# Row tables, bf16 parts of y, window checks and a clearing wait, moved within the first two stages of a graph network kernel

### What is the reference?

```python
deg = segment_sum(ones_like(src), dst, num_segments=n)
deg_inv_sqrt = where(deg > 0, deg ** (-0.5), 0)
msg = (deg_inv_sqrt[src] * deg_inv_sqrt[dst])[:, None] * x[src]
x = layernorm(x + relu(segment_sum(msg, dst, num_segments=n)))
# second layer, on the same edges
g = edge_attr_64 @ Wg.T
h = softplus(x); u = softplus(h @ Wi.T + bi)
u = u + segment_sum(softplus(h[dst] @ Wj.T + bj) * g, src, num_segments=n)
for k in range(3):
    u = u + softplus(softplus(u) @ res_W1[k].T + res_b1[k]) @ res_W2[k].T + res_b2[k]
x = layernorm(x + gate * h + softplus(u) @ Wv.T + bv)
```

### Which lines change?

In the first stage the four splitting instructions move from behind the degree products to the time around the subtractions of `reach_b`, destination rows first, with a semaphore for each load; the 16 products of `slot_tile` move in between the groups of span counts. In the second stage the low parts move from POOL to DVE, a copy of `firsts_ps` from DVE to ACT, the subtraction in the first 1476 columns is left out with its check (another check, on `places`, and the flag of the first stage stand for it), and all checks and places go behind the seven slices. In the third stage DVE waits for the cleared sums ahead of the first addition rather than ahead of the first round.

```diff
-                    sp.dma_start(rows_i[:, 0, :], ins["src_row"]).then_inc(rows_in, 16)
-                    sp.dma_start(rows_i[:, 1, :], ins["dst_row"]).then_inc(rows_in, 16)
+                    sp.dma_start(rows_i[:, 1, :], ins["dst_row"]).then_inc(rows_in[1], 16)
+                    sp.dma_start(rows_i[:, 0, :], ins["src_row"]).then_inc(rows_in[0], 16)
...
+                    def split_row(s_, n):
+                        if n:
+                            dve.wait_ge(parts_made, n)
+                        if n % 2 == 0:
+                            dve.wait_ge(rows_in[s_], 16)
+                            if n:
+                                dve.wait_ge(rows_made, n - 1)
+                            dve.tensor_scalar(part_i, rows_i[:, s_, :], 7, None, ALU.arith_shift_right
+                                              ).then_inc(parts_made, 1)
+                        else:
+                            dve.tensor_scalar(rows_i[:, s_, :], rows_i[:, s_, :], 127, None, ALU.bitwise_and
+                                              ).then_inc(parts_made, 1)
+                    split_row(1, 0)
                     for q in range(STEPS_F):
                         at, to = q * STEP, min((q + 1) * STEP, TT)
                         dve.wait_ge(firsts_made, q + 1)
                         dve.tensor_tensor(reach_b[:, at:to], dst_f[:, at:to], firsts_ps[:, q % 2, 0:to - at],
                                           ALU.subtract).then_inc(reached, 1)
+                        if q == 0:
+                            split_row(1, 1)
+                    split_row(0, 2)
+                    split_row(0, 3)
...
-                    dve.wait_ge(noded, 1)
+                    dve.wait_ge(noded, CS - 2)
...
-                    dve.wait_ge(rows_in, 32)
-                    for s_ in range(2):
-                        if s_:
-                            dve.wait_ge(rows_made, 1)
-                        dve.tensor_scalar(part_i, rows_i[:, s_, :], 7, None, ALU.arith_shift_right).then_inc(parts_made, 1)
-                        dve.wait_ge(parts_made, 2 * s_ + 1)
-                        dve.tensor_scalar(rows_i[:, s_, :], rows_i[:, s_, :], 127, None, ALU.bitwise_and
-                                          ).then_inc(parts_made, 1)
...
-                    for s_ in range(2):
-                        act.wait_ge(parts_made, 2 * s_ + 1)
+                    for n, s_ in enumerate((1, 0)):
+                        act.wait_ge(parts_made, 2 * n + 1)
                         act.copy(rows_b[:, 0, s_, :], part_i).then_inc(rows_made, 1)
-                        act.wait_ge(parts_made, 2 * s_ + 2)
+                        act.wait_ge(parts_made, 2 * n + 2)
                         act.copy(rows_b[:, 1, s_, :], rows_i[:, s_, :]).then_inc(rows_made, 1)
...
-                    pe.wait_ge(slots_made, CTILES)
                     firsts = dst_f[0:1, :].rearrange("p (c k) -> p c k", k=CTILES)
-                    for k in range(CTILES):
-                        m = pe.matmul(node_ps[:, 0:CGROUPS],
-                                      slot_tile[:, k, :, :, :].rearrange("p n r t -> p (n r t)"),
-                                      firsts[:, :, k], start=k == 0, stop=k == CTILES - 1)
-                    m.then_inc(noded, 1)
+                    def slot_nodes(many):
+                        for k in many:
+                            m = pe.matmul(node_ps[:, 0:CGROUPS],
+                                          slot_tile[:, k, :, :, :].rearrange("p n r t -> p (n r t)"),
+                                          firsts[:, :, k], start=k == 0, stop=k == CTILES - 1)
+                        m.then_inc(noded, 1)
...
                         m.then_inc(hots_used, 1)
+                        if k == 0:
+                            pe.wait_ge(slots_made, CTILES)
+                        if k < CS - 2:
+                            slot_nodes(range(k * CTILES // (CS - 2), (k + 1) * CTILES // (CS - 2)))
...
-                            sp.wait_ge(windowed, 2)
-                            sp.dma_start(win_tab, dst_f[:, TD:TT]).then_inc(tables_out, 16)
+                            sp.wait_ge(windowed, 1)
+                            sp.dma_start(win_tab, gathered[:, :]).then_inc(tables_out, 16)
...
-                    for k in range(SLICES):
-                        part = slice(k * ST, (k + 1) * ST)
-                        pool.wait_ge(mid_made, k + 1)
-                        pool.tensor_tensor(yb[:, part, 2, :], conv_sums[:, part, :], yb[:, part, 1, :], ALU.subtract
-                                           ).then_inc(low_made, 1)
...
+                    def parts_low(k):
+                        part = slice(k * ST, (k + 1) * ST)
+                        dve.wait_ge(mid_made, k + 1)
+                        dve.tensor_tensor(yb[:, part, 2, :], conv_sums[:, part, :], yb[:, part, 1, :], ALU.subtract
+                                          ).then_inc(low_made, 1)
                     def take_bases():
                         dve.wait_ge(base_made, 1)
                         dve.memset(base[:, 0, KC:GC], 0.0)
                         dve.tensor_copy(base[:, 0, 0:KC], base_ps[:, 0, 0:KC])
                         dve.tensor_copy(base[:, 1, :], base_ps[:, 1, :]).then_inc(based, 1)
                         dve.tensor_copy(chunk_base[:, :], chunk_ps[:, 0:CH]).then_inc(based, 1)
+                    def make_keys():
                         dve.wait_ge(ends_cast, 2)
                         dve.scalar_tensor_tensor(out=key, in0=key, scalar=float(SPAN), in1=reach_b[:, 0:TD], op0=ALU.mult,
                                                  op1=ALU.add).then_inc(key_made, 1)
+                    def window_rounds():
+                        dve.wait_ge(based, 1)
+                        windows = dst_f[:, TD:TT].rearrange("p (c t) -> p c t", t=GT_)
+                        dve.tensor_tensor(gathered[:, :].rearrange("p (c t) -> p c t", t=GT_), windows,
+                                          base[:, 1, :].unsqueeze(2).to_broadcast([P, GC, GT_]), ALU.subtract
+                                          ).then_inc(windowed, 1)
                     def window_chunks():
-                        dve.wait_ge(firsts_made, 1)
-                        dve.tensor_copy(firsts[:, :], firsts_ps[:, 0:TD])
                         dve.wait_ge(based, 2)
                         dve.tensor_copy(base_i[:, :], chunk_base[0:1, :])
                         dve.tensor_scalar(base_p[:, :], chunk_base[:, :], part_p[:, 0:1], None, ALU.add)
@@ -670,39 +696,6 @@
                                           chunk_base[:, 0:CFULL].unsqueeze(2).to_broadcast([P, CFULL, CT]), ALU.subtract)
                         dve.tensor_scalar(in_window[:, CFULL * CT:TT], dst_f[:, CFULL * CT:TT], chunk_base[:, CH - 1:CH],
                                           None, ALU.subtract).then_inc(windowed, 1)
...
-                    def window_rounds():
-                        dve.wait_ge(windowed, 1)
-                        for side, tiles, width, many in ((0, dst_f[:, 0:TD], DT, KC), (1, dst_f[:, TD:TT], GT_, GC)):
-                            windows = tiles.rearrange("p (c t) -> p c t", t=width)
-                            m = dve.tensor_tensor(windows, windows, base[:, side, 0:many].unsqueeze(2
-                                                  ).to_broadcast([P, many, width]), ALU.subtract)
...
-                    def check_windows():
-                        dve.wait_ge(windowed, 2)
-                        dve.tensor_reduce(reach[:, 0:1], dst_f[:, :], mybir.AxisListType.X, ALU.min)
-                        dve.tensor_reduce(reach[:, 3:4], dst_f[:, :], mybir.AxisListType.X, ALU.max).then_inc(reached, 1)
-                    def check_chunks():
-                        dve.tensor_reduce(reach[:, 2:3], in_window[:, 0:TT], mybir.AxisListType.X, ALU.min)
-                        dve.tensor_reduce(reach[:, 5:6], in_window[:, 0:TT], mybir.AxisListType.X, ALU.max
-                                          ).then_inc(reached, 1)
-                    def check_reach():
-                        dve.tensor_reduce(reach[:, 1:2], reach_b[:, 0:TD], mybir.AxisListType.X, ALU.min)
-                        dve.tensor_reduce(reach[:, 4:5], reach_b[:, 0:TD], mybir.AxisListType.X, ALU.max
-                                          ).then_inc(reached, 1)
-                        dve.wait_ge(reached, 3)
-                        dve.tensor_scalar(within[:, 0:3], reach[:, 0:3], 0.0, None, ALU.is_ge)
-                        dve.tensor_scalar(within[:, 3:4], reach[:, 3:4], float(P), None, ALU.is_lt)
-                        dve.tensor_scalar(within[:, 4:5], reach[:, 4:5], float(SPAN), None, ALU.is_lt)
-                        dve.tensor_scalar(within[:, 5:6], reach[:, 5:6], float(P), None, ALU.is_lt).then_inc(reached, 1)
-                        dve.wait_ge(reached, 4)
-                        dve.tensor_tensor(both[:, :], within[:, 0:3], within[:, 3:6], ALU.mult).then_inc(reached, 1)
```

(80 more changed lines are left out.)

### Where does the old version spend its time?

One profiled execution on the slowest core, in us unless ns is written; L12 is line 12 of the kernel. 1 busy time (PEld: TensorE's weight loads), 2 busy tenths in 40 slices (PEclk: granted clock), 3 DMA queues, 4 the chain that ended last, 5 costly groups with the idle time before them and its releaser, 6 DMA issues. The chain is left out here.

```text
span 7333.7 us, 154628 instructions
## 1 busy us (share of the span) xinstructions
PE 6510.7 (89%) x40083; PEld 4724.5 (64%) x40083; DVE 5247.4 (72%) x20986; ACT 2411.5 (33%) x4536; POOL 4849.5 (66%) x4885
## 2 busy tenths in 40 slices
PE   2899999999998689999999999999999999998755
PEld 2566666666665366666777777777777777777633
DVE  7788888888887755555666667766676666776687
ACT  2555555555554422121111111211111111210154
POOL 3777777777775157777777777777777777773000
PEclk5899999999998666667898989998998988998887
DMA  4444444444444422223555445554554454555511
GB/s 141 145 135 120 134 122 133 131 125 135 120 135 120 148 88 81 80 81 106 143 146 143 140 141 144 149 147 134 143 144 143 135 149 141 144 146 185 171 56 37
DMA packets 557740, 946.02 MB, mean 129 GB/s; under 512 B 152813, under 2 KB 351722, under 8 KB 556938
## 3 DMA queue, kind: packets, MB, share of 16 engines
q1 hardware_dynamic: 378154, 574.21, 28.5%
q0 software_dynamic: 179296, 369.11, 16.1%
HBM read 576.33 MB, written 359.99 MB: 128 GB/s over the span
## 5 line engine op out<-in xcount | busy, mean ns | idle before, releaser
L1917 POOL DMA_INDIRECT sorted_rows<-p_out,p_sidx x3128 | 3125.4, 999 | 976.6 <-issue 934.4
L1173 POOL DMA_INDIRECT wgot<-y_parts,widx x1650 | 1600.7, 970 | 540.0 <-issue 513.8
L1255 PE MATMUL wdense_ps<-yb,wcounts 128*128 128x384 bf16 x8036 | 1651.9, 326 | 0.9 <-issue 0.9
L1400 ACT CAST wcounts<-wcounts_ps 128x686 bf16<-128x686 f32 x1476 | 1246.9, 845 | 895.6 <-PE wcounts_ps L1209 872.8
L1969 PE MATMUL p_back_ps<-p_back_hot,p_back 128*128 128x128 f32 x8000 | 1099.1, 296 | 36.2 <-DVE p_back_hot L2079 34.6
L2044 DVE TENSOR_SCALAR p_hot<-p_ends_ps,p_wbase 128x512 f32<-128x512 f32 x782 | 585.1, 748 | 737.3 <-PE p_ends_ps L1945 709.5
L1255 PEld LDWEIGHTS wdense_ps<-yb,wcounts 128*128 128x128 bf16 x8036 | 786.3, 98 | 458.2 <-issue 2.0
L1969 PEld LDWEIGHTS p_back_ps<-p_back_hot,p_back 128*128 128x128 f32 x8000 | 1008.8, 205 | 99.7 <-DVE p_back_hot L2079 45.6
L1953 PE MATMUL p_filt_ps<-p_wg,p_attr 64*128 64x128 f32 x6256 | 1058.2, 318 | 0.0
L1962 PE MATMUL p_values_ps<-p_window,p_hot 128*128 128x128 f32 x6256 | 1023.8, 315 | 0.0
L1953 PEld LDWEIGHTS p_filt_ps<-p_wg,p_attr 64*128 64x128 f32 x6256 | 889.6, 216 | 199.5 <-issue 197.9
(11 more groups left out here) (238 smaller groups left out, 5991.0 us busy)
## 6 DMA issues: line engine op xcount, KB each, us to landing
p_back<-sorted_rows SPq DMA_DIRECT2D x500, 516.0 KB
p_attr<-in_attr_t SPq DMA_DIRECT2D x782, 128.0 KB
sorted_rows<-zeros SPq DMA_DIRECT2D x39, 2515.5 KB
sorted_rows<-p_out,p_sidx POOLq DMA_INDIRECT x3128
wgot<-y_parts,widx POOLq DMA_INDIRECT x1650
p_rows<-rows_tab SPq DMA_DIRECT2D x782, 2.0 KB
y_parts<-yb SPq DMA_DIRECT2D x7, 1344.0 KB, 5.7
p_window_in<-v_tab SPq DMA_DIRECT2D x131, 64.0 KB
```

Source lines behind the costliest of these rows:

```text
L1173: pool.indirect_dma_start(out=got[:, par, t, :], out_offset=None, in_=y_parts, in_offset=bass.IndirectOffsetOnAxis(ap=idx[:, par, t:t + 1] ...
L1255: m = pe.matmul(sums_ps[:, par, 0:3 * P], counts[:, at, :], yb[:, at, :, :].rearrange("p n f -> p (n f)"), start=at == 0, stop=at == 2 * Y ...
L1400: act.copy(counts[:, half * YH:(half + 1) * YH, 2 * j * SPAN:(2 * j + 2) * SPAN].rearrange("p b (t d) -> p t b d", d=SPAN), counts_ps[:, b ...
L1917: pool.indirect_dma_start(out=sorted_rows, out_offset=bass.IndirectOffsetOnAxis(ap=sidx[:, g, k:k + 1], axis=0), in_=rows[:, g, k, :], in_ ...
```

### How long did it take before?

| what | value |
|---|---|
| time, median of 3 runs | 7333.51 us (7331.99 to 7339.17) |
| the profiled execution's own time | 7335.46 us |
| its span | 7333.7 us |
| busy in the span: PE, DVE, ACT, POOL | 89%, 72%, 33%, 66% |
| PE busy, 260 to 2890 us (third stage) | 2473.09 of 2630 us |
| first stage: splitting the row ends, DVE | 4 instructions, 1.78 to 1.80 us each, from 75.78 us on |
| first stage: the same, casts on ACT | 4 instructions, 2.81 us each, the last from 85.74 us on |
| first stage: DMA of `in_src_row`, then of `in_dst_row` | issued at 1.25 and 1.72 us, landing after 10.1 and 13.4 us |
| second stage: low parts on POOL | 13.87 us for the first three, later ones 3.58 to 3.79 us |
| second stage: reductions for the checks, DVE | 3.40 us over 3136 elements, 1.67 us over 1476 |
| third stage: clearing of `conv_sums` by DMA | 6400 KB, issued at 191.89 us |

### What happened to the run time?

Change in run time: -0.53%.

The changed kernel took 7292.59 us (median of 4 runs, 7284.81 to 7298.72) against 7332.75 us for the kernel before (4 runs, 7327.7 to 7339.17). The ratio is 0.9947 with a 95% interval of 0.9934 to 0.9959: 40 us less, with some 9 us of doubt either way. The profiled execution took 7284.81 us and its span is 7282.9 us, so this trace lies at the quick end of the runs. The two spans differ by 50.8 us, but 12.0 us of that lie behind the last addition of the third stage (4992.2 us before, 4980.2 changed), in a part that took 4995.1 us in a second trace of the changed kernel.

A forecast was written before the change was run, and what follows sets the result against it. The prediction took three places in line before the long rounds, whose savings come off the whole time: 16 + 11 + 13 = 40 us off 7333.5, giving 7294 us, range 7280 to 7312.

The forecast's parts named there:

- 16 us forecast: First stage: storing the row tables earlier lets it end soon after the degree products, saving about 16 us.
- the charge for splits and spread slot products: First stage: 2 us charged for DVE's early splits and for slot products between counts, where TensorE becomes the slower side.
- The 2.5 us allowed: End of the first stage: copies and barrier after the degree products, some 2.5 us.
- 11 us forecast: Second stage, bounded by DVE: 22 - 14 + 8 - 5, about 11 us saved.
- 22 us of stretch and idle time: Second stage: all of DVE's stretch beside POOL's low parts and its idle time, put at 22 us to save.
- 14 us of added work: Second stage: DVE takes over seven low parts at 2.0 us each, 14 us against the saving.
- 8 us saved: Second stage: DVE loses about 8 us of checks, copy and subtraction.
- 5 us of waiting for ACT: Second stage: DVE waits about 5 us for ACT in the last slices, against the saving.
- 13 us forecast: Third stage: without DVE's 18.61 us wait for cleared conv_sums, 13 us saved despite lower clock and clearing DMA.
- The lower clock that it named: Third stage: TensorE starts its first round at once, but at its lower clock; no separate size given.
- way to a slower end: Loads stuck behind clearing, stage two's DVE chain serialized with ACT, costly clock change in rounds: near 7352 us; slower 0.02.

### Why was the prediction right, and where its steps differ?

The main cause of the 40 us is that three holdups ahead of the 82 long rounds of the third stage became shorter, and the rounds took nothing of that back: the first stage's wait for the storing of the row tables (14.9 us less), the time in which DVE (VectorE) stood behind POOL (GpSimd) in the second stage (11.5 us less, net of the work that DVE took over), and DVE's wait for the cleared sums in the third (12.6 us less). Up to the last addition of the third stage the changed kernel is 38.8 us ahead (2341.5 against 2302.7 us), and 36.5 us in a second trace.

**First stage, 16 us forecast, 14.9 measured.** The forecast said that the barrier waited for the storing of the row tables. With the splits alone put back behind the degree products, the second stage started at 97.99 us instead of 83.98, and its time was 7319.89 us, a ratio of 0.9972 to the kernel before instead of 0.9947. So the slot products spread between the counts were not the gain. The term that was sized too low is the charge for splits and spread slot products: 2 us were allowed, and the last degree product ended 3.0 us later. The 2.5 us allowed from that product to the next stage were 2.54.

**Second stage, 11 us forecast, 11.5 measured.** The forecast was that DVE is better off doing the low parts itself for 2 us each than standing behind POOL's. With the low parts alone put back on POOL the stage took 91.06 us instead of 79.92, practically the 91.39 of before. DVE instructions of 0.17 to 2.02 us took 3.5 to 5.4 us there whenever a low part ran. The forecast had not seen that the rest of the rearrangement brings next to nothing by itself (0.3 us): its saved work goes into longer waits for ACT and more stretch. In the sum the terms came out well: for 22 us of stretch and idle time, 18.7 and 3.3; for 14 us of added work, 14.1; for 8 us saved, about 7.4; for 5 us of waiting for ACT, 4.0.

The traces show DVE standing until POOL's instruction is over rather than running more slowly. In the kernel before:

```profile
150.92 3.78 POOL L605 TENSOR_TENSOR yb<-conv_sums,yb 128x1792 bf16<-128x1792 f32 x1 [12.12 <-ACT yb L777]
151.18 3.89 DVE L709 CAST key_ramp<-prep_key_ramp_i 128x686 f16<-128x686 int32 x1
...
171.47 3.58 POOL L605 TENSOR_TENSOR yb<-conv_sums,yb 128x1792 bf16<-128x1792 f32 x1 [7.65 <-ACT yb L777]
173.01 3.91 DVE L649 TENSOR_TENSOR conv_sums<-conv_sums,yb 128x1792 f32<-128x1792 f32 x1 [3.34 <-ACT yb L775]
```

The subtraction at 173.01 us, 2.02 us undisturbed, ended 1.87 us behind the low part; the cast at 151.18 us, 0.51 us undisturbed, ended 0.37 us behind one. Each was over, once POOL was done, in a little less than its usual time.

The Trainium skill, "SBUF — State Buffer", section "Who interferes with whom", says that DVE and GpSimd share one port pair, an exclusive lock that the first comer holds for its whole instruction. It says there that a DVE instruction with two SBUF inputs contends for it with a GpSimd instruction that reads SBUF. It says too that on trn2 `tensor_reduce` never does. With these rules the traces agree on the low parts against DVE's two-input subtractions and on the reductions (3.40 us over 3136 elements while POOL ran a low part of 3.58 us). They do not agree on POOL's root powers over 14 elements, whose inputs also lie in SBUF: DVE's scalings and subtractions over 1792 elements, with two inputs from SBUF, took their usual 2.02 us while they ran. There the measurement decides.

**Third stage, 13 us forecast, 12.6 and 10.4 measured in two traces.** The forecast said that TensorE would start at once but that the clearing DMA would hold back the loads of round 1. It did: DVE stood 7.33 us for them in place of 18.61 us for the clearing. The lower clock that it named was there too: TensorE was granted 0.50 (1.2 GHz) up to 179 us and 1.00 (2.4 GHz) from 180 us on; in the kernel before, 1.00 only from 224 us on. The 2.2 us between the two traces go with the pause of about 3 us ahead of round 1, behind which the clock stayed at 1.00 in the first and was 0.50 for some 5 us in the second. With the early wait alone put back the first addition came 13.6 us later than in the first trace and the time was 7313.65 us (ratio 0.9967). With the clearing issued behind those loads the 7.33 us were gone, so the order in the queue made them; the last addition came at 2302.9 us all the same, in the one trace of that order.

**The end.** The forecast took it that gains ahead of the rounds come off the whole. For the change as a whole that held: 2089.0 and 2089.2 us from first to last addition. It is no rule: with the low parts on POOL that distance was 2081.2 and 2082.3 us, so of the second stage's 11 us only 1 to 5 are left at the last addition between these two kernels, and their times are equal within the scatter (7301.33 and 7299.94 us side by side). The gain of moving the low parts is thus shown for its stage, and not for the whole kernel. The other two gains reach the last addition: it came 13.9 us later with the splits alone put back and 17.9 us later with the early wait alone put back. The forecast's way to a slower end, a changed clock in the rounds, did not come: the granted clock was 1.00 from 230 to 2230 us, before and after.

The time of 7292.59 us lies 1.4 us from the 7294 forecast; that is luck beyond the terms, since the changed kernel measured again gave 7301.33 us and the part behind the last addition alone varied by 15 us.

### What carries over to other kernels?

At a barrier, ask what the stage's last DMA waited for; here the first stage ended with some 10 us in which a table was stored that only a later stage reads, and the work that makes it fitted in 60 us earlier. Work handed to GpSimd beside a busy VectorE is not free: compare what it holds up (3.0 us for each part here) with what it costs on VectorE (2.0 us). And follow such a gain to the end: here it was 11 us in its stage and could not be told from nothing in the whole. A wait can be moved to the first instruction that needs it, but look at what stands behind the awaited DMA in the same queue, and compare stage times before totals where the rest of the kernel scatters by more than the gain.

### What was not expected of the hardware?

- Two kernels with the same program for the third stage, and the same granted clock of 1.00, differed steadily in the pace of its rounds: 2089.2 and 2089.3 us against 2081.2 and 2082.3. TensorE's idle time from 230 to 2230 us was 13.9 against 7.7 us, of which 8.3 against 4.2 us were waits for DVE's one-hots of the keys. Entering the rounds later is not the reason, as with the splits put back they began as late and took 2089.1 us. The cause is open.
- The hindrance works both ways. With DVE's splits moved in front, POOL's 16 mask instructions took 17.77 us instead of 12.97, and a memset of 0.20 us took 1.84 us. With the splits alone put back they took 12.96 and 0.19 us. It cost nothing, as the masks were done at 21.85 us and needed only at 26.32 us.
- Behind two pauses of TensorE of almost the same length, 3.01 and 3.19 us, the granted clock was 1.00 in one trace and 0.50 for some 5 us in the other.
- POOL's powers for the roots, about 3 us each, did not hold DVE up, while its subtractions over 1792 elements did.
